# Cross-attention with keys built in two halves, three score banks on each side, and one exponential per head

**Profiler page.** One profiled execution on the slowest core, in us unless ns is written; L12 is line 12 of the kernel. 1 busy time (PEld: TensorE's weight loads), 2 busy tenths in 40 slices (PEclk: granted clock), 3 DMA queues, 4 the chain that ended last, 5 costly groups with the idle time before them and its releaser, 6 DMA issues. The chain is left out here.

```text
span 1924.0 us, 28232 instructions
## 1 busy us (share of the span) xinstructions
PE 1846.8 (96%) x9769; PEld 1307.8 (68%) x9769; DVE 1064.5 (55%) x2125; ACT 966.6 (50%) x1789; POOL 283.2 (15%) x783
## 2 busy tenths in 40 slices
PE   6999999998999999998998989989989999999998
PEld 4677777776777777764544434434469999999998
DVE  7433443443433434454676867767853336776766
ACT  3533434443434444343576766767753126666651
POOL 1000000000000000042144343343210600000015
PEclk9999999999999999998999999999989999999999
DMA  3100000000100000000000033000010437887756
GB/s 142 34 1 1 23 1 34 1 1 24 34 1 1 22 1 1 1 12 1 1 1 6 2 126 140 0 0 1 1 47 1 183 112 255 291 287 276 273 171 226
DMA packets 73383, 131.54 MB, mean 68 GB/s; under 512 B 4512, under 2 KB 35232, under 8 KB 73248
## 3 DMA queue, kind: packets, MB, share of 16 engines
q1 hardware_dynamic: 68128, 113.01, 17.0%
q0 software_dynamic: 5120, 16.78, 2.6%
HBM read 96.75 MB, written 33.03 MB: 67 GB/s over the span
## 5 line engine op out<-in xcount | busy, mean ns | idle before, releaser
L1561 DVE TENSOR_REDUCE xmax<-ps 128x1 f32<-128x512 f32 x512 | 330.9, 682 | 120.2 <-PE ps L1121 111.0
L1387 ACT ACTIVATE xp<-ps 128x1024 f32<-128x1024 f32 x256 | 263.4, 1031 | 105.9 <-PE ps L1132 104.2
L1319 ACT ACTIVATE probs<-ps,nmax 128x128 f32<-128x128 f32 (+3 forms) x256 | 135.3, 528 | 298.6 <-DVE nmax L1534 297.7
L1534 DVE TENSOR_REDUCE nmax<-ps 128x1 f32<-128x128 f32 (+3 forms) x256 | 124.9, 488 | 238.5 <-PE ps L963 237.4
L1121 PE MATMUL ps<-k,q 64*128 64x512 f32 x496 | 217.5, 479 | 5.3 <-DVE xmax L1561 4.8
L1121 PEld LDWEIGHTS ps<-k,q 64*128 64x128 f32 x496 | 86.8, 188 | 170.6 <-DVE xmax L1561 134.8
L963 PE MATMUL ps<-k_t,q_t 128*128 128x128 f32 (+3 forms) x512 | 198.3, 470 | 0.0
L1132 PE MATMUL ps<-q3m,k 64*128 64x512 f32 x512 | 183.4, 455 | 0.0
L1041 PE MATMUL ps<-pt,v_s 128*128 128x128 f32 (+3 forms) x512 | 159.8, 457 | 2.2 <-ACT pt L1357 1.9
L158 PE MATMUL ps<-ident,probs 128*128 128x128 f32 x704 | 125.1, 282 | 27.3 <-DVE probs L1499 14.8
L158 PEld LDWEIGHTS ps<-ident,probs 128*128 128x128 f32 x704 | 89.6, 144 | 79.8 <-issue 46.8
(11 more groups left out here) (179 smaller groups left out, 3343.5 us busy)
## 6 DMA issues: line engine op xcount, KB each, us to landing
w_raw<-in_w_t SPq DMA_DIRECT2D x56, 704.0 KB, 6.0
w_raw<-in_w_t SPq DMA_DIRECT2D x28, 768.0 KB, 5.9
rows_x<-w_raw SPq DMA_DIRECT2D x1, 9984.0 KB, 29.9
mixed<-rows_x SPq DMA_DIRECT2D x39, 256.0 KB, 4.5
rows_y<-y_s SPq DMA_DIRECT2D x39, 256.0 KB, 5.4
w_raw<-in_w_qkv_t SPq DMA_DIRECT2D x4, 1536.0 KB, 6.8
res<-in_x SPq DMA_DIRECT2D x4, 1024.0 KB, 12.4
w_raw<-in_w_proj_t SPq DMA_DIRECT2D x4, 1024.0 KB, 5.5
```

The lines of the kernel that those rows point to most:

```text
L1319: act.activation(probs[:, u % 4, 0:w], ps[:, S_BANK + u % 2, 0:w], ACT.Exp, bias=nmax[:, u % 4:u % 4 + 1], accum_out=rsum[:, u % 4:u % 4 + ...
L1387: act.activation(xp[:, kv % 2, 2 * pair:2 * pair + 2, t, :], ps[:, XST + 2 * (t % 2):XST + 2 * (t % 2) + 2, :], ACT.Exp, scale=X_SCALE).th ...
L1534: dve.tensor_reduce(nmax[:, u % 4:u % 4 + 1], ps[:, S_BANK + u % 2, 0:w], AX_X, ALU.max, negate=True).then_inc(s_max, 1)
L1561: dve.tensor_reduce(xmax[:, slot, i, h:h + 1], ps[:, bank + u % 2, :], AX_X, ALU.max, negate=True).then_inc(s_xmax, 1)
```

**Starting point.**

| | before |
|---|---|
| profiled execution | 1925.99 us |
| span in the profile | 1924.0 us |
| busy over the span: PE, DVE, ACT, POOL | 1846.8, 1064.5, 966.6, 283.2 us |
| DVE maxima of plain scores, L1561, 128x512 | 512 of 682 ns, idle before them 120.2 us |
| ACT exponentials, L1387, 128x1024 | 256 of 1031 ns, idle before them 105.9 us |
| PE plain scores, L1121 | 496 of 479 ns |
| PE transposed scores, L1132 | 512 of 455 ns |
| PE products with values, L1143 | 1024 of 619 ns |
| mean granted TensorE clock | 0.980 |

**Task.**

```python
NUM_Q_HEADS = 32; NUM_KV_HEADS = 8        # D = 16, four query heads for one key head
qh = q.reshape(B, S, KV, G, D).transpose(0, 2, 3, 1, 4)
kh = k.reshape(B, S, KV, D).transpose(0, 2, 1, 3)
vh = v.reshape(B, S, KV, D).transpose(0, 2, 1, 3)
scores = jnp.einsum('bkgsd,bktd->bkgst', qh, kh) / math.sqrt(D)
weights = softmax(scores, axis=-1)
out = jnp.einsum('bkgst,bktd->bkgsd', weights, vh)
x = x + xattn(layernorm(x), ctx, ctx)
```

**Modification.** Keys of a batch are built in two halves of four key heads each, in the fourth and in the seventh item of the batch before, after the first of that item's two copies of maxima and after its addition of a result. The plain scores use three banks (3, 4, 5), the transposed ones three (0, 1, 2), and each transposed block of 128x512 has its own wait and its own exponential. Each step now has two plain blocks and two transposed ones, in the order s, st of the odd head, st of the even head, s.

```diff
     for k in range(8):
-        units = [("s", next(s_units)) for _ in range(1 if k % 2 else 3)] if m_left >= 1 else []
-        if k % 2 == 0:
-            ops += units[0:1]
-            units = units[1:]
+        units = [("s", next(s_units)) for _ in range(2)] if m_left >= 1 else []
+        ops += units[0:1]
         if m_left >= 0:
-            ops.append(("st", k))
-        ops += units[0:1]
+            ops += [("st", 2 * k + 1), ("st", 2 * k)]
+        ops += units[1:]
         if k in turns and (m_left >= turns[k][2] if turns[k][0] != "o" else kv >= 2):
             ops.append(("t",) + turns[k])
-        ops += units[1:]
...
+BANKS = [0, 1, 2, 0, 1, 2, 0, 1, 2, 0, 1, 2, 0, 1, 2, 1]
+SINCE = [next(d for d in range(1, 17) if BANKS[n - d] == BANKS[n]) for n in range(16)]
+def block_of(n):
+    return n // 8 * 2 + n % 2, n // 2 % TOK_TILES, n ^ 1
...
-        XST, XS, XO, XT = 0, 4, 6, 7
+        XST, XS, XO, XT = 0, 3, 6, 7
...
-            def build_keys(b):
+            def build_keys(b, part):
                 pool.wait_ge(s_ctx, 16 * b + 16)
-                both = [ctx_h[:, i].unsqueeze(2).to_broadcast([P, KV, 2, XD]) for i in range(TOK_TILES)]
+                kvs = slice(part * KV // 2, (part + 1) * KV // 2)
+                shape = [P, KV // 2, 2, XD]
+                both = [ctx_h[:, i, kvs].unsqueeze(2).to_broadcast(shape) for i in range(TOK_TILES)]
...
-                    if kv == KV - 3 and not last:
-                        pool.wait_ge(s_kt, m + 3)
-                        pool.wait_ge(s_vx, m + 3)
-                        build_keys(b + 1)
...
                         put_maxima((kv + 1) % 4, 0, 16 * m + 24, 2 * m + 3)
                     if not (first and kv < 2):
                         add_result(b, kv, m)
+                    if kv in (3, KV - 2) and not last:
+                        pool.wait_ge(s_kt, KV * b + (KV // 2 if kv == 3 else KV))
+                        pool.wait_ge(s_vx, KV * b + (KV // 2 if kv == 3 else KV))
+                        build_keys(b + 1, int(kv != 3))
...
-                        pe.wait_ge(s_xmax, 16 * m + 16 + op[1] - 1)
-                        pe.matmul(ps[:, XS + op[1] % 2, :], q3[half_of(h), (kv + 1) % 2, h // 2, i * P:(i + 1) * P],
+                        pe.wait_ge(s_xmax, 16 * m + 16 + op[1] - SINCE[op[1]] + 1)
+                        pe.matmul(ps[:, XS + BANKS[op[1]], :], q3[half_of(h), (kv + 1) % 2, h // 2, i * P:(i + 1) * P],
                                   k3[half_of(h), (kv + 1) % 4, :], start=True, stop=True).then_inc(s_xs, 1)
...
-                            pe.wait_ge(s_xe, 8 * m + op[1] - 1)
-                        for h in (2 * pair, 2 * pair + 1):
-                            ins = pe.matmul(ps[:, XST + 2 * (t % 2) + h % 2, :], k3[half_of(h), kv % 4, t * P:(t + 1) * P],
-                                            q3m[half_of(h), pair, :], start=True, stop=True)
-                        ins.then_inc(s_st, 1)
+                            pe.wait_ge(s_xe, 16 * m + n - SINCE[n] + 1)
+                        pe.matmul(ps[:, XST + BANKS[n], :], k3[half_of(h), kv % 4, t * P:(t + 1) * P],
+                                  q3m[half_of(h), h // 2, :], start=True, stop=True).then_inc(s_st, 1)
...
-                        act.activation(xp[:, kv % 2, 2 * pair:2 * pair + 2, t, :],
-                                       ps[:, XST + 2 * (t % 2):XST + 2 * (t % 2) + 2, :], ACT.Exp,
+                        h, t, n = block_of(op[1])
+                        act.wait_ge(s_st, 16 * m + n + 1)
+                        act.activation(xp[:, kv % 2, h, t, :], ps[:, XST + BANKS[n], :], ACT.Exp,
                                        scale=X_SCALE).then_inc(s_xe, 1)
```

More of the change, by code:

```diff
@@ L241, in score_of @@
     return u // 8 * 2 + u % 2, u % 8 // 2
+BANKS = [0, 1, 2, 0, 1, 2, 0, 1, 2, 0, 1, 2, 0, 1, 2, 1]
+SINCE = [next(d for d in range(1, 17) if BANKS[n - d] == BANKS[n]) for n in range(16)]
+assert min(SINCE) == 2
+def block_of(n):
+    return n // 8 * 2 + n % 2, n // 2 % TOK_TILES, n ^ 1
 def half_of(h):
@@ L647, in _ @@
             with sp.Fori(0, BATCH - 1) as b:
-                sp.wait_ge(s_kc, TOK_TILES * b + TOK_TILES)
+                sp.wait_ge(s_kc, 2 * TOK_TILES * b + 2 * TOK_TILES)
                 sp.dma_start(ctx_s[:, :, :], ctx_v[b + 1]).then_inc(s_ctx, 16)
@@ L779, in high @@
                 return pool.tensor_tensor(dst.bitcast(F32R), src, one, ALU.mult)
-            def build_keys(b):
+            def build_keys(b, part):
                 pool.wait_ge(s_ctx, 16 * b + 16)
-                both = [ctx_h[:, i].unsqueeze(2).to_broadcast([P, KV, 2, XD]) for i in range(TOK_TILES)]
-                one = ones[:, :].unsqueeze(2).unsqueeze(3).to_broadcast([P, KV, 2, XD])
+                kvs = slice(part * KV // 2, (part + 1) * KV // 2)
+                shape = [P, KV // 2, 2, XD]
+                both = [ctx_h[:, i, kvs].unsqueeze(2).to_broadcast(shape) for i in range(TOK_TILES)]
+                one = ones[:, :].unsqueeze(2).unsqueeze(3).to_broadcast(shape)
                 for i in range(TOK_TILES):
                     for n in (0, 2):
-                        pool.tensor_tensor(kc[:, i, :, :, n * XD:(n + 1) * XD].bitcast(F32R), both[i], one, ALU.mult)\
+                        pool.tensor_tensor(kc[:, i, kvs, :, n * XD:(n + 1) * XD].bitcast(F32R), both[i], one, ALU.mult)\
                             .then_inc(s_pc, 1)
-                pool.wait_ge(s_pc, 5 + 8 * b + 8)
+                pool.wait_ge(s_pc, 5 + 16 * b + 8 * part + 8)
                 for i in range(TOK_TILES):
-                    pool.tensor_tensor(kc[:, i, :, :, XD:2 * XD].bitcast(F32R), both[i], kc[:, i, :, :, 0:XD],
+                    pool.tensor_tensor(kc[:, i, kvs, :, XD:2 * XD].bitcast(F32R), both[i], kc[:, i, kvs, :, 0:XD],
                                        ALU.subtract).then_inc(s_kc, 1)
@@ L820, in put_maxima @@
                                    xq[:, slot, :, heads, X_ONE], ALU.subtract).then_inc(s_mq, 1)
-            build_keys(0)
+            build_keys(0, 0)
+            build_keys(0, 1)
             pool.wait_ge(s_kc, TOK_TILES)
@@ L852, in cross @@
                     if not (last and kv >= KV - 2):
-                        if kv == KV - 2:
-                            pool.wait_ge(s_kc, TOK_TILES * b + 2 * TOK_TILES)
+                        if kv in (2, KV - 2):
+                            pool.wait_ge(s_kc, 2 * TOK_TILES * b + (2 if kv == 2 else 3) * TOK_TILES)
                         if not (first and kv < 2):
@@ L1093, in cross @@
                         if kind == "k":
-                            pe.wait_ge(s_kc, TOK_TILES * (b + (kv + 2) // KV) + TOK_TILES)
+                            pe.wait_ge(s_kc, 2 * TOK_TILES * (b + (kv + 2) // KV)
+                                       + TOK_TILES * (1 + (kv + 2) % KV // (KV // 2)))
                             for i in range(TOK_TILES):
@@ L1119, in cross @@
                             pe.wait_ge(s_ta, start)
-                        pe.wait_ge(s_xmax, 16 * m + 16 + op[1] - 1)
-                        pe.matmul(ps[:, XS + op[1] % 2, :], q3[half_of(h), (kv + 1) % 2, h // 2, i * P:(i + 1) * P],
+                        pe.wait_ge(s_xmax, 16 * m + 16 + op[1] - SINCE[op[1]] + 1)
+                        pe.matmul(ps[:, XS + BANKS[op[1]], :], q3[half_of(h), (kv + 1) % 2, h // 2, i * P:(i + 1) * P],
                                   k3[half_of(h), (kv + 1) % 4, :], start=True, stop=True).then_inc(s_xs, 1)
                     elif op[0] == "st":
-                        pair, t = op[1] // TOK_TILES, op[1] % TOK_TILES
-                        if op[1] == 0:
+                        h, t, n = block_of(op[1])
+                        if n == 0:
                             pe.wait_ge(s_ta, start - 1 if ("s", 0) in steps else start)
-                        if op[1] == 4:
+                        if n == 8:
                             pe.wait_ge(s_ta, start + (3 if ahead2 else 1))
-                        if not (isinstance(m, int) and 8 * m + op[1] < 2):
-                            pe.wait_ge(s_xe, 8 * m + op[1] - 1)
-                        for h in (2 * pair, 2 * pair + 1):
-                            ins = pe.matmul(ps[:, XST + 2 * (t % 2) + h % 2, :], k3[half_of(h), kv % 4, t * P:(t + 1) * P],
-                                            q3m[half_of(h), pair, :], start=True, stop=True)
-                        ins.then_inc(s_st, 1)
+                        if not (isinstance(m, int) and 16 * m + n < SINCE[n]):
+                            pe.wait_ge(s_xe, 16 * m + n - SINCE[n] + 1)
+                        pe.matmul(ps[:, XST + BANKS[n], :], k3[half_of(h), kv % 4, t * P:(t + 1) * P],
+                                  q3m[half_of(h), h // 2, :], start=True, stop=True).then_inc(s_st, 1)
                     elif op[0] == "pv":
@@ L1140, in cross @@
                                 pe.wait_ge(s_oe, m - 1)
-                        pe.wait_ge(s_xe, 8 * m - (TOK_TILES - 1 - j))
```

(14 more changed lines are left out.)

**Predicted.** TensorE was taken to set the pace in cross-attention. Items 1.6 us shorter, times 32, gave 51 us, and fewer stalls behind key builds 15 us: 1920.7 - 51 - 15 = about 1855 us, range 1825 to 1890.

**After the run.** Run time went down by 1.7%.

The changed kernel takes 1886.00 us (median of four runs, 1882.75 to 1893.01), against 1919.85 us of the kernel before on the same chips (1916.56 to 1920.68). The ratio is 0.9832, with a 95% interval of 0.9800 to 0.9863: faster by 1.7%, about 34 us. That is clear of the noise, but under the 2% from which a change counts as faster here; the forecast had given 0.90 to faster and 0.05 to about the same. The forecast time was 1855 us, 65 us less than before, with a range of 1825 to 1890 us. The direction held and 1886.00 us lies inside the range, but the gain is only about half of the one forecast.

A forecast was written before the change was run, and what follows sets the result against it.

The forecast's parts named there:

- Stalls behind the builds of keys: Cross-attention: building all keys delays the maxima's copy, so TensorE idles; three stalls cost about 18 us, half builds save about 15.
- three slots of about 0.22 us: Score matmuls, old order even, even, odd, odd half: only the middle two overlap, so a group of four takes 0.66 us.
- two slots, 0.44 us: Score matmuls, new order even, odd, even, odd: neighbours overlap, saving 0.22 us in each of eight groups, 1.8 us an item.
- most of 0.36 us in every second group: Score matmuls: the third bank removes most of the 0.36 us by which every second group is longer, another 1.4 us.
- VectorE and ScalarE give part back: Cross-attention items: VectorE about 11 us busy ordinarily, ScalarE at most 12 to 13; items about 12.9 us, above the 11.3 floor.

**Why the prediction was right in direction and twice too large.**

**The main cause of the outcome.** The kernel is faster by 34 us for two reasons: keys built in halves no longer stall TensorE, and in half of its places the new order of the score matmuls is faster. Building keys in halves, alone, took the kernel before from 1920.47 to 1903.14 us, 17 us. The new order of the four score matmuls of a step, undone alone in the changed kernel, gave 1902.96 us in place of 1886.00 us, another 17 us. The third bank and the one exponential per head, which came with it, brought nothing net by themselves: keys in halves alone took 1903.14 us, and the whole change without the new order 1902.96 us. The shares depend on which is taken first: with keys built whole again in the changed kernel it took 1910.47 us, 24 us more, since each stall is 7.3 us long there and 6.6 us in the kernel before.

**Stalls behind the builds of keys: right.** The prediction put the three stalls, in which TensorE waits for GpSimd's build of all keys, at 18 us and their saving at 15 us. The three stalled items were 6.5 to 6.7 us longer than others: 4.7 us of idle time, and most of the rest from the granted clock, which was 0.50 behind the idle time (1264 to 1270 us in the kernel before). They lost all of that, 20 us in sum; with the halves alone the kernel was 17 us faster, since 2.1 us went back at the turn of the loop.

**The group of four matmuls, "three slots of about 0.22 us" to "two slots, 0.44 us" in eight groups, 1.8 us an item: wrong, and the step that failed.** The prediction read the 0.66 us that a group took before as three streams of columns and nothing else, and expected the new order to need two. Two things were wrong in it. First, a group has a part that is not the streaming. With half of the columns the four matmuls took 0.44 to 0.47 us in place of 0.67 us; worked out from these two points, an estimate, two slots of 0.22 us stream, and about 0.055 us for each of the four comes on top. By that estimate four in the same half take 1.10 us (measured 1.13 us) and the old order 0.88 us (measured 0.82 us behind a turn). Neighbours in different halves do overlap in the new order, as the prediction had it, but the group ends at 0.67 us and not at 0.44 us. Second, of the eight groups of an item only the four that follow a turn gained when the order alone was changed, from 0.82 to 0.67 us where nothing else waits, and 0.13 to 0.16 us in each. The four that follow the products took 0.66 us in either order. The prediction took its 0.66 us from one of those and applied the gain to all. Why the old order costs nothing behind the products is not settled: the trace gives the next weight load 1.00 us after the products began in every kernel, and shows nothing of what may already go on under them. Together the order is worth 0.6 us an item, not 1.8 us.

The Trainium skill, page "TensorE: Matmul & The Clock Gate", section "Measured speedup vs the span model", gives the time of matmuls in different tiles as that of one matmul and some 4 ns for each further tile. For a pair here the runs show 0.33 us, where four in one half took 0.28 us each: the overlap is there, but a pair, each matmul of which has new weights here, costs 0.05 us more than one, not 4 ns. By the page's rule, an estimate with the 0.28 us of this case, the group would be near twice that, 0.56 us; it took 0.67 us, and the measurement decides.

**The third bank, "most of 0.36 us in every second group", 1.4 us an item: mis-sized.** Before, a group behind a turn took 1.02 us and a group behind the products 0.66 us. Of the 1.02 us, about 0.2 us were a wait for a maximum, which the third bank took away in the two middle pairs; with the new banks and the old order 0.82 us is left without any wait for a bank, and the order took another 0.16 us. In the first and the last pair next to nothing was gained: their group took 1.05 us before, and takes 1.00 to 1.07 us in the first and 1.15 us in the last after. In the first it is followed by a turn whose bank ScalarE has not emptied, and in the last the sixteenth transposed block waits 0.27 us for an exponential two blocks back. So the wait moved to other banks there. The net gain of banks and exponentials was 0.17 us an ordinary item, not 1.4 us.

**VectorE and ScalarE give part back: right in kind, and the smaller part.** An item with normalisation, VectorE 13.31 us busy, went only from 14.53 to 14.35 us; its last plain score waits 0.81 us for a maximum. ScalarE, forecast at 12 to 13 us at most, was busy 11.4 us. An ordinary item ended at 13.7 us where 12.9 us was forecast as the mean, 0.8 us less than before in place of 1.6 us. Over the stage, all that the change does beside the halves gave 13.3 us (439.07 us with the halves alone, 425.79 us with all of it, 2.4 us of loss at the turn of the loop among it), where 51 us was forecast.

**The turn of the loop: not seen.** A large store of zeros stands in its queue behind the last load of context, which waits for the keys of the third batch. The second half of these is built one item later, so the store starts 11 us ahead of TensorE's jump back to the head of the loop in place of 33 us. The item there went from 18.42 to 22.90 us. With the store held back until after the turn it took 14.38 us and the kernel 1875.33 us. So the change pays 4.5 us for it, and the kernel before paid about 4 us already. Counted together, the stalls' 19.8 us and about 17 us from all other items, less 4.5 us at the loop, make the 32.0 us by which the stage became shorter.

What stood still was not the same in all kernels. In the changed one TensorE's own branch took 8.43 us, and 0.24 us with the store held back. In the kernel before, and with the halves alone, it took 0.24 and 0.23 us, though in the latter the transfer engines were full (389 GB/s); there VectorE idled 4.21 and 6.11 us behind its branch, and TensorE waited for its maximum. So a full queue alone does not decide whether TensorE's branch is slow, and what else does stays open.

The Trainium skill, page "Runtime: NRT & Kernel Launch", section "Instruction fetch mechanics", says that a taken branch out of the loaded pages waits for a transfer that fetches the target's page. The trace agrees as far as it can show it: the 8.43 us are the branch's own, no wait on another engine ends them, and they went away with the other transfers. That the late thing was the program itself is argued, not shown: from 1142 to 1149 us the changed kernel has four packets of the queues for instructions among 1247 others, and the trace does not say whose they are.

**What to carry to other kernels.**

A slot that a trace shows holds more than its streaming: before a reordering is priced, divide the time of a group by columns and by instructions, and look whether all of its places in the schedule (behind a turn, behind the products) behave alike, since here only half of them gained. When waits are removed from one bank, follow the next hand-over of each other bank, because the last one in line takes over the wait. And when work is moved, ask which transfers wait for its end, and what they will now meet: the jump at the end of a loop, met by a full transfer queue, cost 8.5 us here (22.90 against 14.38 us for the item), and one more wait on the store avoided it.

**What the runs showed of the hardware that was not expected.**

Two matmuls of 64 rows and 512 columns in different halves of the partitions, each with its own weights, took 0.33 us together, and a single one with no partner 0.28 us; about 0.055 us for each, an estimate, did not depend on its columns (the group of four went from 0.67 us to between 0.44 and 0.47 us when they were halved). Two exponentials of 512 columns in a row took 1.09 us and one of 1024 columns 1.03 us, so splitting them cost ScalarE only 0.06 us a pair. At the turn of a loop TensorE paused 7.12 us while the transfer engines ran full at 356 to 379 GB/s, and hardly at all (the item was 0.7 us longer than its neighbours) when they were idle. VectorE can be the one that pauses: 4.21 us in the kernel before and 6.11 us with the halves alone, while TensorE's branch took 0.24 and 0.23 us.
